# Ten of the last group's 28 projections, one behind each answer of a threshold search

### What does this kernel compute?

```python
B, L, D = (1, 256, 128)
E, H, G, K = (64, 32, 64, 16)

def _grouped_routing_scores(router_scores):
    T, En = router_scores.shape
    Tq = T // G
    budget = Tq * K
    order = jnp.argsort(-router_scores, axis=0)
    sorted_vals = jnp.take_along_axis(router_scores, order, axis=0)
    group_score = sorted_vals.reshape(Tq, G, En).sum(axis=1)
    _, top_flat = jax.lax.top_k(group_score.reshape(-1), budget)
    ...
    fs = jnp.where(mask, router_scores, 0.0)
    return fs / (fs.sum(axis=-1, keepdims=True) + 1e-06)

router_scores = jax.nn.softmax(xt @ Wr + br, axis=-1)
fs = _grouped_routing_scores(router_scores)
up = jnp.einsum('td,edh->teh', xt, Wup) + bup
gate = jnp.einsum('td,edh->teh', xt, Wgate) + bgate
h = jax.nn.silu(up) * gate * fs[:, :, None]
out = jnp.einsum('teh,ehd->td', h, Wdown) + fs @ bdown
```

### Which lines change?

The helper that issues the projections takes the list of tiles that it is to issue. The last group's first 18 projections stay ahead of the search, and the other ten follow one by one, each issued on TensorE right behind one of the ten answers. Nothing else is changed; ScalarE takes the same tiles in the same order.

```diff
-                    def multiply_group(turn, g):
+                    def multiply(turn, g, tiles):
                         x = m.xT[:, bass.ds(512 * g, 512)]
-                        for j in range(CHUNKS * TILES):
+                        for j in tiles:
                             u, (k, is_up) = j // TILES, kind_of[j % TILES]
                             c = 4 * u + k
                             w = (wu if is_up else wg)[:, EC * c:EC * c + EC, :].rearrange("p e h -> p (e h)")
                             wait_past(pe, taken, CHUNKS * TILES * turn + j - 3)
                             pe.matmul(psV[:, j % 4, :], w, x, start=True, stop=True).then_inc(multiplied, 1)
 
-                    multiply_group(0, 1)
+                    multiply(0, 1, range(CHUNKS * TILES))
                     with pe.Fori(1, GROUPS2 - 1) as turn:
-                        multiply_group(turn, turn + 1)
+                        multiply(turn, turn + 1, range(CHUNKS * TILES))
                     pe.wait_ge(swapped, 1)
                     for b in range(4):
                         wait_past(pe, swap_taken, b - 1)
                         pe.matmul(psW[:, b % 2, :], mats[:, SWAP, :], quarter(A, b), start=True, stop=True).then_inc(swap_in, 1)
-                    multiply_group(GROUPS2 - 1, 0)
+                    AHEAD = CHUNKS * TILES - ROUNDS
+                    multiply(GROUPS2 - 1, 0, range(AHEAD))
                     for k in range(ROUNDS):
                         pe.wait_ge(counted, k + 1)
                         pe.matmul(psC[:, 0:TRIED], mats[:, ALL, :], tried[:, :], start=True, stop=True).then_inc(total_ready, 1)
+                        multiply(GROUPS2 - 1, 0, [AHEAD + k])
```

### What did one profiled run look like?

The page is one execution under the profiler, slowest core; times in us unless marked ns, Lnnn a source line. Parts: engine busy times, 40 slices in busy tenths (PEclk is TensorE's granted clock), DMA queues, the critical chain, the costliest instruction groups (busy, mean ns, idle before and its releaser), DMA issues. The chain is left out here.

```text
span 2101.6 us, 46036 instructions
## 1 busy us (share of the span) xinstructions
PE 1615.8 (77%) x14574; PEld 1131.0 (54%) x14579; DVE 1420.2 (68%) x3509; ACT 786.4 (37%) x1658; POOL 820.8 (39%) x809
## 2 busy tenths in 40 slices
PE   5999935634888879986885999639998887179992
PEld 4777732223666646654763444327776666055551
DVE  6888867766787644466886999666556687953332
ACT  4555524687333323323433887400000443122221
POOL 3888804294332250063320000015554331037883
PEclk9999987855899799996997999859999799555555
DMA  5333304900111511111114777137774121334446
GB/s 140 80 79 79 78 24 131 274 1 21 40 47 30 179 41 43 40 41 49 54 40 83 304 314 301 48 85 280 275 257 144 45 57 55 97 69 82 81 82 148
DMA packets 242439, 226.80 MB, mean 108 GB/s; under 512 B 105698, under 2 KB 225314, under 8 KB 234914
## 3 DMA queue, kind: packets, MB, share of 16 engines
q1 hardware_dynamic: 217042, 154.96, 24.6%
q10 hardware_dynamic: 10960, 55.87, 7.6%
q0 software_dynamic: 14336, 14.69, 3.9%
HBM read 129.94 MB, written 92.90 MB: 106 GB/s over the span
## 5 line engine op out<-in xcount | busy, mean ns | idle before, releaser
L643 POOL TENSOR_TENSOR at_KM<-at_K,at_mask 128x512 f32<-128x512 f32 x96 | 99.8, 1040 | 307.0 <-PE at_psS L668 244.1
L718 ACT ACTIVATE at_ET<-at_psT 128x512 f32<-128x512 f32 x192 | 114.6, 597 | 248.9 <-PE at_psT L677 248.9
L2012 POOL TENSOR_TENSOR gr_work<-gr_ring 128x512 f32<-128x512 f32 x96 | 121.5, 1277 | 104.3 <-DVE gr_work L2048 97.1
L753 DVE TENSOR_REDUCE at_mx<-at_psS 128x16 f32<-128x1024 f32 x96 | 117.6, 1225 | 57.1 <-PE at_psS L668 56.8
L2101 PEld LDWEIGHTS gr_psY<-gr_wd,gr_work 128*128 128x128 f32 x1024 | 134.8, 196 | 38.7 <-DVE gr_work L2048 22.3
L2101 PE MATMUL gr_psY<-gr_wd,gr_work 128*128 128x128 f32 x1024 | 142.4, 283 | 10.2 <-DVE gr_work L2048 10.1
L400 POOL TENSOR_TENSOR at_E<-at_Z,at_mx 128x512 f32<-128x512 f32 x128 | 130.8, 1043 | 44.1 <-PE at_psT L445 28.4
L690 PE MATMUL at_psO<-at_VZ,at_ET 128*64 128x18 f32 x3072 | 111.9, 216 | 39.9 <-ACT at_ET L718 39.8
L677 PE MATMUL at_psT<-kept_ident,at_Z 128*128 128x128 f32 x768 | 132.4, 298 | 10.4 <-DVE at_Z L766 5.2
L690 PEld LDWEIGHTS at_psO<-at_VZ,at_ET 128*64 128x64 f32 x3072 | 103.1, 143 | 58.4 <-ACT at_ET L718 37.0
L1934 PE MATMUL gr_psV<-kept_xT,gr_wu 128*128 (+1 forms) x256 | 125.9, 592 | 0.8 <-ACT gr_V L1803 0.8
(11 more groups left out here) (550 smaller groups left out, 4195.1 us busy)
## 6 DMA issues: line engine op xcount, KB each, us to landing
gr_spill<-gr_ring SPq DMA_DIRECT2D x28, 1792.0 KB, 5.7
gr_ring<-gr_spill ACTq DMA_DIRECT2D x28, 1792.0 KB, 7.1
at_amask<-mask_Bx16xSxS_ff SPq DMA_DIRECT2D x128, 128.0 KB, 2.9
kv_values<-bit_VS SPq DMA_DIRECT2D x32, 432.0 KB, 6.6
at_VZ<-kv_values SPq DMA_DIRECT2D x96, 144.0 KB, 2.2
kv_keys<-bit_KS SPq DMA_DIRECT2D x8, 768.0 KB, 6.9
at_K<-kv_keys SPq DMA_DIRECT2D x96, 64.0 KB, 1.9
cap_acc<-cap_zero SPq DMA_DIRECT2D x2, 2112.0 KB, 12.6
```

The lines of the kernel that those rows point to most:

```text
L643: pool.tensor_tensor(KM[:, s % 2, :, :], K[:, s, :].unsqueeze(1).broadcast_to([P, 4, P]), mask4[:, :].unsqueeze(2).broadcast_to([P, 4, P]) ...
L718: act.activation(ET[:, 4 * a:4 * a + 4, :].rearrange("p r q -> p (r q)"), psT[:, :], ACT.Exp, scale=QK_SCALE).then_inc(exped, 1)
L753: dve.tensor_reduce(mx[:, :].rearrange("p (g v) -> p g v", v=4), psS[:, :, 0:256].rearrange("p g (v k) -> p g v k", k=SEQ), AX.X, ALU.max) ...
L2012: pool.tensor_tensor(tp[:, s % 4, :], ring[:, s // 4, first, :], ring[:, s // 4, first + 1, :], ALU.mult).then_inc(pooled, 1)
```

### What were the times without the change?

| what | value |
|---|---|
| time, median of 3 (lowest to highest) | 2104.02 us (2103.9 to 2107.18) |
| time of the profiled execution | 2103.53 us |
| its span | 2101.6 us |
| mean granted TensorE clock | 0.831 |
| TensorE matmul busy | 1615.8 us (77%) |
| VectorE busy | 1420.2 us (68%) |
| ScalarE busy | 786.4 us (37%) |
| GpSimd busy | 820.8 us (39%) |
| VectorE idle for `psC` (L1876), 1300 to 1400 us | 10.3 us in 10 waits, longest 6.8 us |

### What was predicted before the run?

The prediction took VectorE to set the pace where the change acts, with TensorE serving it. 6.7 us of wait plus about 1.3 us of clock made 8.0 us, from 2104.0 to 2096.0 us, range 2092.5 to 2100.0 us.

### Faster or slower?

Change in run time: -0.36%.

Over 22 executions of each, the changed kernel took 2101.57 us (median, 2092.24 to 2111.66) and the kernel before 2106.28 us (2098.77 to 2126.12). The ratio is 0.9964, 95% interval 0.9946 to 0.9982: faster by 3.8 to 11.4 us, 7.6 us at the middle. The two medians lie 4.7 us apart. A second set (12 and 17 executions) gave 0.9972 (0.9953 to 0.9990), 5.9 us. Single executions of either kernel spread by 14 to 27 us within a set, so the reasons are read from stretches of the profile. The profiled execution of after has a span of 2097.2 us, against 2101.6.

A forecast was written before the change was run, and what follows sets the result against it.

The forecast's parts named there:

- a wait that goes: VectorE's wait for the search's first answer shrinks from 6.84 to 0.16 us as ten projections leave TensorE's queue: 6.7 us.
- a faster clock in the search: TensorE busy about 60% of a round keeps the clock up; seven rounds at 2.09 instead of 2.30 us: about 1.3 us.
- the projections would be hidden: In each search round, answer (0.4 us) and projection (0.85, about 1.7 at half clock) fit under VectorE's next candidates and count.
- The feared case: Each later search answer waits for a half-clock projection: nine times 1.7 us, giving 2112.6 us; slower by over 0.2% had 0.02.
- roughly 0.4: In each search round, TensorE's time for one answer, in us, beside 0.85 us for a projection.
- everything behind the search only moves forward: Code after the search just starts earlier; no gain or loss of its own was put in the sum.
- a possible 1.5 us: Upper limit of the clock's gain in the search: seven rounds at 2.09 instead of 2.30 us save up to 1.5 us.

The follow-up runs named there:

- the second execution: The changed kernel profiled once more with nothing edited: routing stretch 62.93 us, against 71.29 us in the kernel before; first wait 0.16 us, search 19.86 us.

### Why was the prediction right?

The prediction was 2096.0 us from 2104.02 us, 8.0 us less: 6.7 us for a wait that goes and about 1.3 us for a faster clock in the search. The ratio 0.9964 (interval 0.9946 to 0.9982) over 22 executions of each makes 2096.4 us of 2104.02 us. The median of the changed kernel itself, 2101.57 us, lies above the range of 2092.5 to 2100.0 us; over the same executions the kernel before had a median of 2106.28 us, not the 2104.02 us of the three that the forecast started from.

The main cause is the one long wait of VectorE. The last group's 28 projections stood ahead of the first answer of the search on TensorE's in-order queue, and VectorE waited 6.84 us for it. With ten of them behind the answers it waited 0.16 us, in each of three executions: 6.68 us, where the prediction had 6.7. The size of this term follows the number moved: with five moved the wait was 2.55 us. Moving alone is not enough, however. With all ten behind the last answer instead, the first wait was gone as well, but the next question, for which VectorE waits right behind the search, was waited for by 10.48 us, and the routing stretch (from the take of the swap to the start of the second block) took 73.53 us against 71.29 us before and 62.48 us with one behind each answer.

The second cause is TensorE's clock, which the prediction put at about 1.3 us, all of it in the search. With 4.9 us of matmuls in 20.7 us of search, the granted clock fell to half and a round went from 2.10 to 2.30 us. With the ten projections between the answers it averaged 0.91 of full, and the search was 1.20 us shorter and the stretch behind it, in which VectorE puts three more questions to TensorE, 0.93 us. Two more executions (clock 0.83 and 0.77) had the search 0.85 and 0.65 us shorter, and the stretch behind it 0.83 us shorter and 0.63 us longer. So the term in the search was somewhat too large in all three, and that the sum came out near is in part luck: the clock's gain behind the search, which the prediction left out, made up for it in two of them. Added products that nobody reads, with no projection moved, shortened the stretch by 1.67 us, from 71.29 to 69.62 us. With the ten left out altogether it took 65.03 us, all rounds at 2.30 us, which is 0.4 to 2.6 us more than with the ten computed. The levels are 2.4 and 1.2 GHz. The Trainium skill, page "TensorE: Matmul & The Clock Gate", section "What's actually happening", says that "the default state is throttled, and activity releases the throttle"; by that rule work without a reader should raise the clock as real work does, and the added products bear it out.

That the projections would be hidden was right for the rounds: the two at half clock in the second execution, and the one in the first, took 2.30 us, no more than a round without a projection at that clock. The feared case, in which each answer waits for the whole projection ahead of it, did not come; TensorE's pause between two answers, 1.71 us in the kernel before, is as long as a projection at half clock. An answer took TensorE 0.39 us at full clock, where the forecast had roughly 0.4 without a row for it.

One sentence was wrong: that everything behind the search only moves forward, a term put at nothing. The tenth projection stands ahead of the question behind the search with only 0.9 us to hide in. Where the clock happened to be at half there, VectorE waited 2.63 us for that question, against 1.17 at full clock and 2.01 at half clock before the change, with no projection in its way. Three executions of the changed kernel had 62.48, 62.93 and 64.59 us in the routing stretch for this reason and for the one to three slow rounds: gains of 8.8, 8.4 and 6.7 us over the one profiled execution before, which straddle the 8.0 forecast. The clock still fell in the search with the projections in it, which the forecast had allowed for by taking 1.3 of a possible 1.5 us.

The first profiled execution as a whole shows only 4.4 us, because code that the change does not touch varied. The second block took 237.8 us before and 239.3 us after, then 237.5 and 236.7 us in two more executions of the changed kernel. A group of 512 tokens there takes 26.3 us at full clock and 27.4 to 27.9 us with a brief fall of the clock in it; before had three such groups, the changed kernel four, three and two. The stretch behind it took 476.4 us before and 478.8 to 480.3 us in the three executions after; it was 476.3 us in a variant with five projections moved and 483.5 us in the one with ten left out. I take this for spread as well, but no experiment separated it.

### What carries over to other kernels?

On an in-order queue, work that is only needed later should stand in the gaps between the answers that another engine waits for, one piece to a gap that is longer than the piece at TensorE's half clock, and none ahead of a question that comes sooner than that. Fill such gaps with real work first, since it also keeps the clock up; where a known wait stands ahead of a dense stretch, fill it to its end: 14 products without a reader, while the second block's input arrived by DMA, made that block about 3.6 us shorter. Ten such products ended 3.9 us too early, the clock fell again, and the start of the block was no faster (42.91 us, against 42.17 to 43.04 without them and 38.66 with 14). A variant with 19 projections ahead, one behind each of nine answers and the 14 products took 0.9922 (0.9892 to 0.9951) of the time before, against 0.9964 (0.9946 to 0.9982) for the change alone. The two intervals touch, and the same variant with one more product behind each answer took 0.9947, so the gain of the 14 products rests on the block's own times and not on the totals.

### What was not expected of the hardware?

- The clock fell in the search although TensorE had matmuls in 14.1 of 19.5 us and no pause in it longer than 0.75 us. It fell in other rounds in each execution. With the ten projections left out it was at half from the first round, where the kernel before kept it up for two rounds. With TensorE nearly always at work (two products behind each answer) it did not fall once it was up.
- The second block, in which TensorE was busy for 47 of 50 us, still had none to four brief falls of the clock in its steady part, at 1.1 to 1.7 us each, though its code there is the same in every variant; three executions of the changed kernel had four, three and two. What decides their number stays open.
- Two projections and an answer fit into a round of 2.10 us at full clock, with VectorE waiting no longer than with one (0.16 us). It takes 0.43 us from an answer's start until VectorE has it, but the next projection starts 0.24 us behind that start, so the answer's 0.43 us and twice 0.86 us do not add up to 2.15.
